# Layer 3's end: the sums of three column blocks leave PSUM ahead of the last tiles; small operations fused

**Trace summary.** One profiled execution on the slowest core, in us unless ns is written; L12 is line 12 of the kernel. 1 busy time (PEld: TensorE's weight loads), 2 busy tenths in 40 slices (PEclk: granted clock), 3 DMA queues, 4 the chain that ended last, 5 costly groups with the idle time before them and its releaser, 6 DMA issues.

```text
span 985.5 us, 18012 instructions
## 1 busy us (share of the span) xinstructions
PE 886.1 (90%) x7000; PEld 328.1 (33%) x7000; DVE 721.0 (73%) x1180; ACT 542.8 (55%) x945; POOL 540.6 (55%) x664
## 2 busy tenths in 40 slices
PE   6799999999998999999999589999979669999960
PEld 6633222222221222222223422233333234556640
DVE  3656557888787888888787778411569669999977
ACT  2689666666664666666664277001130148878830
POOL 3367559889897898989886300000000017878832
PEclk9879999999998999999999779999969977999985
DMA  9671211111211102121100000000000000000000
GB/s 173 151 132 35 55 59 42 45 62 25 76 38 56 38 23 79 36 70 31 27 24 13 1 1 1 1 2 1 1 1 1 1 0 1 1 0 1 1 1 21
DMA packets 23035, 32.64 MB, mean 33 GB/s; under 512 B 14587, under 2 KB 14715, under 8 KB 21926
## 3 DMA queue, kind: packets, MB, share of 16 engines
q1 hardware_dynamic: 20646, 23.11, 8.2%
q0 software_dynamic: 2304, 8.39, 4.7%
HBM read 38.58 MB, written 1.29 MB: 40 GB/s over the span
## 4 chain that ended last, share of the span: by engine, by line
PE 73%; DVE 20%; issue 4%; ACT 2%; DMA 1%; POOL 0%; DVEq 0%; ACTq 0%
PE ps L1335 23%; PE ps L1345 11%; PE ps L1517 8%; PE ps L1322 6%; DVE big L507 6%; PE ps L1314 4%; PE ps L1465 3%; PE ps L1555 3%; DVE big L891 2%; PE ps L1191 2%; DVE big L504 2%; PE ps L1586 2%; PE ps L1563 1%; PE ps L1302 1%; DVE big L641 1%
## 5 line engine op out<-in xcount | busy, mean ns | idle before, releaser
L641 DVE COPY_PREDICATED big<-mask,ps 128x512 f32<-128x512 uint8 x512 | 341.4, 730 | 116.4 <-PE ps L1322 111.7
L446 POOL TENSOR_SCALAR big<-big 128x512 f32<-128x512 f32 x512 | 355.4, 710 | 82.6 <-PE ps L1345 79.8
L1054 ACT ACTIVATE ps<-ps 128x512 f32<-128x512 f32 x512 | 268.7, 584 | 146.3 <-PE ps L1314 146.0
L1335 PE MATMUL ps<-big 128*32 128x512 f32 x2048 | 255.8, 604 | 0.0
L476 POOL TENSOR_TENSOR big<-big 128x512 f32<-128x512 f32 x34 | 56.1, 1649 | 262.4 <-ACT big L1141 262.3
L1345 PE MATMUL ps<-big 128*32 128x512 f32 x1024 | 135.5, 601 | 0.0
L1314 PE MATMUL ps<-op_r,op_l 18*128 18x512 bf16 x512 | 113.0, 388 | 6.3 <-DVE big L641 4.6
L1335 PEld LDWEIGHTS ps<-big 128*32 128x32 f32 x2048 | 53.8, 109 | 120.2 <-issue 110.5
L1322 PE MATMUL ps<-op_r,op_l 9*128 9x512 bf16 x512 | 75.3, 391 | 0.1
L1586 PE MATMUL ps<-big 66*128 66x512 f32 (+3 forms) x160 | 69.1, 562 | 3.5 <-DVE big L891 2.2
L507 DVE TENSOR_TENSOR big<-big,mask 128x1024 f32<-128x1024 f32 (+4 forms) x72 | 67.0, 957 | 6.0 <-ACT big L1082 4.5
(11 more groups left out here) (289 smaller groups left out, 1092.0 us busy)
## 6 DMA issues: line engine op xcount, KB each, us to landing
big<-max_scratch SPq DMA_DIRECT2D x8, 1024.0 KB, 4.8
big<-rden_scratch SPq DMA_DIRECT2D x30, 256.0 KB, 3.3
big<-in_adj_dram POOLq DMA_DIRECT2D x12, 512.0 KB, 9.4
op_l<-split_scratch SPq DMA_DIRECT2D x56, 36.0 KB
op_r<-split_scratch SPq DMA_DIRECT2D x56, 36.0 KB
work<-in_adj_dram POOLq DMA_DIRECT2D x2, 512.0 KB, 12.5
h_nat<-in_adj_dram POOLq DMA_DIRECT2D x2, 512.0 KB, 11.8
x_nat<-in_x_dram SPq DMA_DIRECT2D x1, 512.0 KB, 5.0
```

The costliest lines, as they stand in the source:

```text
L446: pool.tensor_scalar(ring[:, k % RING, :], vrow[:, head % 2, i0:i0 + HALF], HUGE, g0[:, head, jt:jt + 1], ALU.min, ALU.max).then_inc(s["ba ...
L641: dve.copy_predicated(ring[:, k % RING, :], mask[:, jt, i0:i0 + HALF], ps[:, slot("tile", k), :])\
L1054: act.activation(ps[:, at_slot, :], ps[:, at_slot, :], ACT.Relu, scale=-1.0).then_inc(s["relus"], 1)
L1335: m = pe.matmul(ps[32 * w:32 * (w + 1), MAIN, :], vp[:, head, jt + w // 2, 32 * (w % 2):32 * (w % 2 + 1)], ring[:, (u + w // 2) % RING, :] ...
```

**Starting point.**

| what | us |
|---|---|
| time, median of 3 runs (lowest to highest) | 983.93 (983.79 to 986.63) |
| the profiled execution's own time | 987.26 |
| its span in the profile | 985.5 |
| last sum of layer 3 done, first copy out of PSUM starts | 953.70 |
| turned sums in PSUM, copy to `z` starts | 956.23 |
| `y` (half of `v`) complete, its square starts | 965.73 |
| `th_in` given (input of `tanh` done) | 971.87 |
| coefficients done, last five large operations start | 975.42 |
| last operation on `x` starts (it takes 1.23) | 979.96 |
| output DMA issued | 981.22 |

**Reference program.**

```python
h = jnp.maximum(_layernorm(x, axis=-1), 0.0)
x = x + _L3_gnn_ref(h, adj)

def _mobius_add(x, y):
    x2 = jnp.sum(x * x, axis=-1, keepdims=True)
    y2 = jnp.sum(y * y, axis=-1, keepdims=True)
    xy = jnp.sum(x * y, axis=-1, keepdims=True)
    num = (1.0 + 2.0 * xy + y2) * x + (1.0 - x2) * y
    den = 1.0 + 2.0 * xy + x2 * y2
    return num / jnp.maximum(den, EPS)

def _lambda_x(x):
    return 2.0 / jnp.clip(1.0 - jnp.sum(x * x, axis=-1, keepdims=True), EPS, None)

def _logmap(y, x):
    u = _mobius_add(-x, y)
    un = jnp.clip(jnp.linalg.norm(u, axis=-1, keepdims=True), EPS, 1.0 - 1e-05)
    return 2.0 / _lambda_x(x) * jnp.arctanh(un) * (u / un)

def _expmap(v, x):
    vn = jnp.clip(jnp.linalg.norm(v, axis=-1, keepdims=True), EPS, None)
    second = jnp.tanh(_lambda_x(x) * vn * 0.5) * (v / vn)
    return _mobius_add(x, second)

logs = jax.vmap(lambda xi: _logmap(x, xi))(x)
v = jnp.sum(jnp.where((adj > 0)[..., None], logs, 0.0), axis=1)
return _expmap(v, x)
```

**Patch.** The diagonal units of row tiles 10 and 14 (and of 2 and 6) come one place earlier, so that block 2 is complete one unit earlier. ScalarE copies banks 4, 5 and 6 one at a time when each is complete, and TensorE turns their twelve pieces back into the same banks ahead of the products of the last unit. VectorE multiplies `h` with the turned sums of these three banks and reduces them, and after that copies bank 7, which is turned and multiplied alone. `z` is gone: VectorE and ScalarE read PSUM. The scaling by `beta`, which was one GpSimd operation, is 16 ScalarE operations of 128x64, with the factor as scale; the square of `y` is one ScalarE operation. The dot product of `h` and `y` is worked out from per-row scalars in place of a GpSimd product and a reduction. The factor `half_ball` moves from a pass over `y` into operations on 128x16. Of the chain of 128x16 operations several are fused.

```diff
@@ -201,8 +201,7 @@

         at[0] = 3 * N
         g3 = part(2 * NT * DX).rearrange("p (v t d) -> p v t d", v=2, t=NT)
-        at[0] = 3 * N
-        z = part(NT * DX).rearrange("p (t d) -> p t d", t=NT)
+        at[0] = NT * N - 2 * NT * D
         w3 = part(NT * D).rearrange("p (t d) -> p t d", t=NT)

         ps = ctx.enter_context(nc.psum_tensor("ps", [P, 8, HALF], F32))
@@ -222,9 +221,9 @@
             based crossed relus floored selected products denned main_free den_free den_dma den_in rden_ready rden_dma rrow_in0 rrow_in1 normed added
             last_den last_rows acc_rows out_turned fold_ready x_ready q_slots k_slots kq_parts relu_ready squared means scaled x_back wkq_ready cent_done h_copied kq_ready kqn_done big_ready kq_t big_b big_s
             big_bias e_scores e_exp e_masked e_products y_read y_turned y_ready y_products wh_done
-            wh_ready s2_done hc_ready hc_turned hTc_ready row_bc gated products2 denned2 half2_out acc2_out den2_out den2_turned
+            wh_ready hc_ready hc_turned hTc_ready row_bc gated products2 denned2 half2_out acc2_out den2_out den2_turned
             x2 den dis den_c dis_c logs ratio un l1 l2 art scl scl_e wgt wm3 turned3
-            mirrored sums z_turned th_in th h3_ready h2_ready beta_ready s2_scaled v_ready h_dot coef_ready
+            mirrored sums z_turned th_in th h3_ready h2_ready beta_ready dotted z_scaled last_read y_ready3 y_squared coef_ready
             h_scaled g_turned g_read g_read_b""".split()
         s = {n: ctx.enter_context(nc.semaphore(n)) for n in names}
         adj_in = [ctx.enter_context(nc.semaphore(f"adj_in{n}")) for n in range(NHOME)]
@@ -361,12 +360,12 @@
         TILES3 = [[diagonal(0)]] + [[(0, c, 0, TB)] for c in range(1, BLOCKS)]
         for jt in range(1, NT):
             TILES3 += [[(jt, c, 0, TB)] for c in range(BLOCKS - 1, jt // TB, -1)]
+            if jt % (2 * TB) == TB:
+                TILES3.append([diagonal(jt - 2), diagonal(jt + 2)])
             if jt % TB == 0:
                 TILES3.append([diagonal(jt)])
             elif jt % TB == 3:
                 TILES3.append([diagonal(jt - 2), diagonal(jt)])
-            elif jt % (2 * TB) == TB + 2:
-                TILES3.append([diagonal(jt - TB), diagonal(jt)])
         n3 = len(TILES3)

         def pieces(k):
@@ -479,13 +478,8 @@
                     pool.wait_ge(s["l2"], k)
                     pool.tensor_tensor(wD[:, u, :], wD[:, u, :], wC[:, u, :], ALU.subtract).then_inc(s["art"], 1)

-            hf = h[:, :, 0:D]
-            pool.wait_ge(s["beta_ready"], 1)
-            pool.tensor_tensor(y[:, :, :], z[:, :, 0:D], bc(stat[:, 0, :]), ALU.mult).then_inc(s["s2_scaled"], 1)
-            pool.wait_ge(s["v_ready"], 1)
-            pool.tensor_tensor(work[:, :, :], hf, y[:, :, :], ALU.mult).then_inc(s["h_dot"], 1)
             pool.wait_ge(s["coef_ready"], 1)
-            pool.tensor_tensor(work[:, :, :], hf, bc(stat[:, 4, :]), ALU.mult).then_inc(s["h_scaled"], 1)
+            pool.tensor_tensor(work[:, :, :], h[:, :, 0:D], bc(stat[:, 4, :]), ALU.mult).then_inc(s["h_scaled"], 1)


         @block.vector
@@ -901,58 +895,74 @@
                         r = tt(wC[:, u, at:at + width], wD[:, u, at:at + width],
                                mask[:, jt, c * HALF + i0:c * HALF + i0 + width], ALU.mult)
                     r.then_inc(s["wm3"], 1)
-            dve.wait_ge(s["sums"], n3)
-            dve.tensor_copy(yT[0:DX, 0:TW], ps[0:DX, 4:6, :].rearrange("p b n -> p (b n)")).then_inc(s["y_read"], 1)
-            dve.wait_ge(s["z_turned"], 1)
-            link(dve.tensor_copy(z[:, :, :], ps[:, 0:4, :].rearrange("p b (t d) -> p (b t) d", d=P)[:, :, 0:DX]))
             hf, n2 = h[:, :, 0:D], h[:, :, DA:DX].rearrange("p t o -> p (t o)")
-            S2, S1, S3 = z[:, :, 0:D], z[:, :, D], z[:, :, DA]
-
-            def dot(dst, a, b):
-                link(tt(w3[:, :, :], a, b, ALU.mult))
-                link(dve.reduce_sum(dst, w3[:, :, :], AX.X))
-
-            beta, c2 = stat[:, 0, :], stat[:, 1, :]
-            yy = small[:, 40:40 + NT]
+            z4 = ps[:, 4:8, :].rearrange("p b (t d) -> p b t d", d=P)
+
+            def by_bank(v):
+
+                return v.rearrange("p (b t) d -> p b t d", t=TB)
+
+            def by_bank1(v):
+
+                return v.rearrange("p (b t) -> p b t", t=TB)
+
+            beta, c2, hS, a, t2 = stat[:, 0, :], stat[:, 1, :], stat[:, 2, :], stat[:, 3, :], stat[:, 5, :]
+            s13 = stat[:, 7, :]
+            yy, rc2, hy = small[:, 40:40 + NT], small[:, 24:24 + NT], small[:, 8:8 + NT]
+            half_ball = 0.5 * (1.0 - 1e-5)
             ts(beta, n2, -1.0, 1.0, ALU.mult, ALU.add).then_inc(s["beta_ready"], 1)
             dve.wait_ge(s["beta_ready"], 1)
             link(ts(c2, beta, BALL_EPS, None, ALU.max))
-            dot(stat[:, 2, :], hf, S2)
-            link(dve.scalar_tensor_tensor(stat[:, 2, :], stat[:, 2, :], -2.0, S1, ALU.mult, ALU.add))
-            link(tt(stat[:, 2, :], stat[:, 2, :], S3, ALU.add))
-            link(tt(work[:, :, :], hf, bc(stat[:, 2, :]), ALU.mult))
-            dve.wait_ge(s["s2_scaled"], 1)
-            link(tt(y[:, :, :], y[:, :, :], work[:, :, :], ALU.subtract))
-
-            ts(y[:, :, :], y[:, :, :], 0.5 * (1.0 - 1e-5), None, ALU.mult).then_inc(s["v_ready"], 1)
-            dve.wait_ge(s["v_ready"], 1)
-
-            dot(yy, y[:, :, :], y[:, :, :])
-            link(ts(stat[:, 3, :], yy, 1e-30, None, ALU.max))
-            root(stat[:, 7, :], stat[:, 3, :])
-
-            link(tt(stat[:, 6, :], stat[:, 6, :], c2, ALU.mult))
-            link(ts(stat[:, 6, :], stat[:, 6, :], BALL_EPS, None, ALU.max))
-            link(dve.reciprocal(stat[:, 7, :], stat[:, 6, :]))
-            link(tt(stat[:, 7, :], stat[:, 7, :], c2, ALU.mult))
-            dve.reciprocal(stat[:, 3, :], stat[:, 7, :]).then_inc(s["th_in"], 1)
-            dve.wait_ge(s["h_dot"], 1)
-            link(dve.reduce_sum(stat[:, 2, :], work[:, :, :], AX.X))
+            link(dve.reciprocal(rc2, c2))
+
+            def dots(b0, b1):
+
+                of = slice(b0 * TB, b1 * TB)
+                link(tt(by_bank(w3)[:, b0:b1, :, :], by_bank(hf)[:, b0:b1, :, :], z4[:, b0:b1, :, 0:D], ALU.mult))
+                dve.reduce_sum(by_bank1(s13)[:, b0:b1, :], z4[:, b0:b1, :, D:DX], AX.X).then_inc(s["dotted"], 1)
+                link(dve.reduce_sum(hS[:, of], w3[:, of, :], AX.X))
+
+            dve.wait_ge(s["z_turned"], BLOCKS - 1)
+            dots(0, BLOCKS - 1)
+            dve.wait_ge(s["sums"], n3)
+            dve.tensor_copy(yT[0:DX, N - HALF:N], ps[0:DX, 7, :]).then_inc(s["last_read"], 1)
+            dve.wait_ge(s["z_turned"], BLOCKS)
+            dots(BLOCKS - 1, BLOCKS)
+            dve.wait_ge(s["dotted"], 2)
+            link(dve.scalar_tensor_tensor(a, hS, -2.0, s13, ALU.mult, ALU.add))
+            link(tt(work[:, :, :], hf, bc(a), ALU.mult))
+            dve.wait_ge(s["z_scaled"], 1)
+            tt(y[:, :, :], y[:, :, :], work[:, :, :], ALU.subtract).then_inc(s["y_ready3"], 1)
+            tt(hy, beta, hS, ALU.mult)
+            link(tt(a, a, n2, ALU.mult))
+            link(tt(hy, hy, a, ALU.subtract))
+            dve.wait_ge(s["y_squared"], 1)
+            link(dve.reduce_sum(yy, w3[:, :, :], AX.X))
+            ts(stat[:, 4, :], yy, half_ball ** 2, 1e-30, ALU.mult, ALU.max).then_inc(s["ln_var"], 1)
+            roots[0] += 1
+            dve.wait_ge(s["ln_std"], roots[0])
+            link(dve.reciprocal(stat[:, 6, :], stat[:, 5, :]))
+            link(tt(stat[:, 6, :], stat[:, 6, :], stat[:, 4, :], ALU.mult))
+            link(tt(stat[:, 6, :], stat[:, 6, :], stat[:, 5, :], ALU.add))
+            link(dve.scalar_tensor_tensor(stat[:, 6, :], stat[:, 6, :], 0.5, c2, ALU.mult, ALU.mult))
+            dve.scalar_tensor_tensor(stat[:, 3, :], stat[:, 6, :], BALL_EPS, rc2, ALU.max, ALU.mult).then_inc(s["th_in"], 1)
+            dve.wait_ge(s["th_in"], 1)
+            link(dve.reciprocal(stat[:, 7, :], stat[:, 3, :]))
             dve.wait_ge(s["th"], 1)
-            link(tt(stat[:, 5, :], stat[:, 5, :], stat[:, 7, :], ALU.mult))
-            link(tt(stat[:, 2, :], stat[:, 2, :], stat[:, 5, :], ALU.mult))
-            link(tt(stat[:, 3, :], yy, stat[:, 5, :], ALU.mult))
-            link(tt(stat[:, 3, :], stat[:, 3, :], stat[:, 5, :], ALU.mult))
-            link(ts(stat[:, 2, :], stat[:, 2, :], 2.0, 1.0, ALU.mult, ALU.add))
-            link(tt(stat[:, 4, :], stat[:, 2, :], stat[:, 3, :], ALU.add))
-            link(tt(stat[:, 3, :], stat[:, 3, :], n2, ALU.mult))
-            link(tt(stat[:, 2, :], stat[:, 2, :], stat[:, 3, :], ALU.add))
-            link(ts(stat[:, 2, :], stat[:, 2, :], BALL_EPS, None, ALU.max))
-            link(dve.reciprocal(stat[:, 2, :], stat[:, 2, :]))
+            link(dve.scalar_tensor_tensor(t2, t2, half_ball, stat[:, 7, :], ALU.mult, ALU.mult))
+            tt(hy, hy, t2, ALU.mult)
+            link(tt(yy, yy, t2, ALU.mult))
+            tt(beta, beta, t2, ALU.mult)
```

(45 more changed lines are left out.)

**Outcome.** The kernel now needs 0.82% less time.

| | before | changed |
|---|---|---|
| median of 4 runs, us | 985.27 | 978.10 |
| lowest to highest, us | 983.79 to 986.63 | 976.71 to 978.48 |
| profiled execution: own time, span, us | 987.26, 985.5 | 977.81, 976.0 |
| from the last turned weighting on VectorE to the output DMA, us | 31.21 | 22.27 |
| layer 3's 34 units, from their first weighting to the last turned one, us | 139.33 | 140.39 |

The medians lie 7.2 us apart. The ratio of the runs is 0.9918 with a 95% interval of 0.9900 to 0.9937, which is 8.1 us of 985.27, with 6.2 to 9.9 as bounds. In the kernel before that row is

The account below looks back on a forecast made before the run. After 953.70 a serial chain, nearly all on VectorE, sets the end, so what leaves it is saved in full: 5.6 + 1.0 + 1.0 + 0.65 = 8.3 us, 983.9 to 975.6. Predicted 975.7 us, range 973.3 to 979.2.

Parts of the forecast that it names:

- The way to `y`: From 953.70 until `y` is complete: copy to `z`, stalled product and pass over `y` go, `y` complete near 960.1, 5.6 us saved.
- The last bank's copy: VectorE copies the last bank only after multiplying and reducing three banks, until 955.4; the copy, about 0.65 us, starts 0.8 late.
- Sixteen small ScalarE operations: Scalings on the stretch before `y`: about 0.24 us each, ending near 958.5, just before VectorE wants them.
- The feared case: Copies, reordered units or turns hold up the unit pipeline; small ScalarE operations cost 0.5 us each, 4 us: 987.5; slower 0.03.
- The norm: Square on ScalarE (1.0 us) and 1.23 us reduction replace 1.23, 1.22, a stalled 0.77 and 0.17: 1.0 us saved.
- Root to `tanh`: Root to `th_in`: five small operations against ten, with the 1.28 us table load ending just behind them: 1.0 us saved.
- Up to the coefficients: Fourth stage, up to the coefficients: 0.65 us saved, mainly the lost 1.09 us reduction.
- The last large operations: Last five large operations stay at 5.8 us, with the same collision of GpSimd and VectorE.
- The reordered units: Ahead of the end: no cost in the sum, named only as possibly holding up the unit pipeline in the slower case.

**Why the prediction was right in its sum, and where it missed.**

The change was forecast to take 8.3 us off 983.9 and to end at 975.7 us. Measured were 978.1 us against 985.27 for the kernel before: 7.2 us between the medians, and 8.1 us by the ratio (6.2 to 9.9). Of the 2.4 us by which the time lies above the forecast, 1.3 are the kernel before, which measured 985.27 and not 983.93.

The main cause is that behind the last weightings of layer 3 the kernel before is a chain with hardly any overlap, and that the change takes 8.94 us out of this serial end (31.21 to 22.27 us in the traces) and gives 1.06 us back in the units ahead of it. The difference, 7.9 us, lies within the measured interval. With the new chain behind `y` alone the end was 4.16 us shorter, 0.72 of them the pass over `y` that is gone; what else the change does on the way to `y` has the other 4.78.

- **The way to `y`: forecast 5.6 us, measured 5.50.** 0.72 us of it is the pass over `y` that is gone. The parts tried alone are the early turns and GpSimd. With the turns put back behind the last unit the end was 1.54 us longer. With only GpSimd's scaling moved to ScalarE it was 1.58 us shorter, since the product on VectorE fell from 2.81 to 1.22 us. The remaining 1.7 us are argued from the timelines and were not tried alone: the copy to `z` (1.26 us) is gone, VectorE's copy of the last sums takes 0.69 us in place of 1.22, and a few small operations left the path, against what the split products cost.
- **The last bank's copy was to start 0.8 us late** behind the products of the other three. It did: it started at 954.76, as VectorE came free, 0.87 us after the last sums at 953.89.
- **Sixteen small ScalarE operations were to cost 0.24 us each and end just in time.** They took 3.62 us, 0.226 each, and ended 0.87 us early. Nothing waited. The feared case, 0.5 us each, did not come; its time of 987.5 us was also added up 0.4 too low, since 4 us on top of 983.9 are 987.9.
- **The norm: forecast 1.0, measured 0.91. Root to `tanh`: forecast 1.0, measured 1.12.** As forecast, the load of ScalarE's table for `tanh` is what ends last there: `tanh` starts 0.2 us after its input is ready. By these figures, fusing yet more between root and `tanh` would bring nothing.
- **Up to the coefficients: forecast 0.65, measured 0.87.** Besides the reduction, by the timelines, more of the small operations no longer wait for one another.
- **The last large operations (five by the forecast, four in the timeline) were to "stay at 5.8 us" with the same collision of GpSimd and VectorE: missed, 5.32 in place of 5.86.** The collision stayed, but its order turned. GpSimd used to start first and hold up a small operation; now a large VectorE operation starts first, and 0.54 us less is lost. With the new chain behind `y` alone this stage took 5.32 too.
- **The reordered units: the failed step.** The sum put them at nothing; they were named only in the way to a slower time. They cost 1.06 us. All three traces with the new order have 140.37 to 140.42 us for the units, all four with the old one 139.31 to 139.35. One and the same VectorE operation with two SBUF inputs, 0.68 us long when it starts 0.15 us ahead of GpSimd, takes 1.80 when GpSimd is 0.03 us ahead. So the sum came out near by luck in part: the two misses, 0.6 us more saved in the end and 1.06 us lost in the units, nearly cancelled.

With the old order of the units put back into the changed kernel, the end was 0.41 us longer and the units 1.08 shorter. That kernel measured 0.9907 (0.9889 to 0.9924) of before, against 0.9918 (0.9900 to 0.9937) for the change: by the traces 0.67 us better, by the times not to be told apart.

Layers 0 to 2 are untouched, and yet the first weighting of layer 3 starts at 808.07 to 810.87 us in the seven traces, in no relation to what was changed (before 810.68, changed 809.10). This spread is the reason why one or two microseconds are read here from stretches of a trace and not from whole times.

**What to carry to other kernels.**

When a kernel ends in a chain with no overlap, sum what leaves it; but cost the reordering that makes room for it too, in the stage ahead, which is the busy one. Where VectorE and GpSimd both work on SBUF, a shift of 0.2 us in who starts first can be worth 1.1 us: here the new order brought one more such hold among 34 units, and the units took 1.06 us more. Move what only pre-scales or squares to an engine that idles, and fuse small operations only until something else, such as a table load, ends last.

**What the runs showed of the hardware.**

- Not every VectorE operation is held. In the kernel before (timeline below) GpSimd's product starts 0.05 us behind VectorE's, which ends at 966.96, and is over 2.02 us later, at 968.98; a like product that had started ahead of VectorE took 1.90 (957.77 to 959.67). The reduction inside these 2.02 us takes its usual 1.22, but the 128x16 operation behind it, with one SBUF input and a constant, starts at 968.25 and takes 0.77 us in place of 0.17.

```profile
965.73 1.23 DVE L507 TENSOR_TENSOR big<-y_nat 128x1024 f32<-128x1024 f32 x1
965.78 3.20 POOL L486 TENSOR_TENSOR work<-h_nat,y_nat 128x1024 f32<-128x1024 f32 x1 [6.11 <-DVE y_nat L503]
966.99 1.22 DVE L913 TENSOR_REDUCE small<-big 128x16 f32<-128x1024 f32 x1
```

- Which engine wins repeats: the intervals between the 34 units of two kernels with the same order agree within 0.04 us. The operation that takes 0.68 us for unit 25 with the old order and 1.80 with the new one takes 1.72 to 1.81 us for units 6, 10 and 14 in all seven traces (units counted from 0); GpSimd starts 0.02 to 0.10 us ahead of it there each time.
- Four TensorE turns of 66x66 took 0.70 us at a granted clock of 0.50 (1.2 GHz), after 2.9 us of TensorE without work, and 0.46 at 1.00 (2.4 GHz), after 1.6 us.
- Each table load took 1.28 us, and the activation behind it started 0.02 us later (962.56 + 1.28, then 963.86). The Trainium skill (ScalarE: Activation LUTs, What ACT_TABLE_LOAD costs) states about 1.28 us for the load and 1.38 more for a drain, 2.66 in all. The trace agrees with the first. For the second it shows no gap: the load starts 0.02 us after the root ends (962.33 + 0.21, then 962.56). The 1.28 measured decide.
